# A fused attention and mixture-of-experts layer: the row pipeline rearranged, and the activation's split in the shared feed-forward

### Which function is being tuned?

```python
def _qdq(x):
    s = jnp.maximum(jnp.max(jnp.abs(x), axis=-1, keepdims=True) / 127.0, 1e-08)
    return jnp.clip(jnp.round(x / s), -127.0, 127.0) * s
def _layernorm(x, axis=-1, eps=1e-05):
    return (x - mean(x)) / jnp.sqrt(var(x) + eps)
# attention, x = _layernorm(x), 16 heads of 32
q = _qdq(x) @ _qdq(wq).T + bq
k, v = jnp.split(cond @ wkv.T + bkv, 2, axis=-1)
attn = softmax(q k^T / sqrt(32))
out = _qdq(attn v) @ _qdq(wp).T + bp
# x = x + tanh(g0) * attention ; x = x + tanh(g1) * ffn(_layernorm(x))
# ffn: grouped top-k routing (4 groups of 8 experts, 2 groups, 4 experts), capacity 128, and
shared = jax.nn.silu(x @ shared_gate) * (x @ shared_up) @ shared_down
```

### What was edited?

- The four transposed row tiles and the row scales of the next batch (`x_tiles`) are made in group 2, steps 7 to 11, no longer at the first step of group 3.
- The standard deviations come from a logarithm and an exponential, followed by one Newton step, in place of a square root and a reciprocal. The Newton step is on GpSimd for all but the last batch's output rows. Tables are named by hand at four places.
- The clip is one VectorE operation on the BF16 integers, in place of four on the FP32 rows ahead of them.
- q's high part is made by ScalarE; its scale is folded into the weight's scale.
- In the shared feed-forward, ScalarE makes the activation's high part. In blocks 0 to 5 a routing piece follows the products of its chunk and stands ahead of the low part; it stood ahead of the products before.
- Some steps are renumbered, and value tiles of group 0 come last on VectorE in their step.

```diff
-V_AT = {6: 1, 7: 2, 8: 4, 9: 5, 10: 7, 11: 8, 12: 10}
+V_AT = {6: 1, 7: 2, 8: 4, 9: 5, 10: 8, 11: 10, 12: 11}
-X_STATS, X_STD, X_RSTD, X_NORM, X_AMAX, X_SCALE = (1, 2), 3, 4, (5, 6), {6: (0, 1), 7: (2,), 8: (3,)}, 8
-X_ROUND, X_CLIP, X_INT = (9, 10), (10, 11), (11, 12)
-O_SCALE, O_ROUND, O_CLIP, O_INT, O_TURN, Y_AT = 3, (4, 5), (5, 6), (7, 8), 9, 10
-H_STD, H_RSTD, H_NORM, LATE_HEADS = 1, 2, (3, 4), 10
+X_STATS, X_STD, X_RSTD, X_NORM, X_AMAX, X_SCALE = (1, 2), 3, 6, (6, 7), {7: (0, 1), 8: (2, 3)}, 8
+X_ROUND, X_INT, X_CLIP = (9, 10), (10, 11), 12
+O_SCALE, O_ROUND, O_INT, O_CLIP, O_TURN, Y_AT = 4, (4, 5), (6, 7), 8, 9, 10
+H_STD, H_NORM, LATE_HEADS = 0, (3, 4), KT - 1
+TURN_X = (7, 8, 9, 10, 11)
...
-    return (x_tiles(nb) if ng == 0 else []) + [("q", nb, ng)]
+    return [("q", nb, ng)]
...
     if g == 2 and b + 1 < B:
         tiles += [("ctxT", b + 1, t) for t in range(KT) if CTX_AT[t] == kt]
+        tiles += [key for key, at in zip(x_tiles(b + 1), TURN_X) if at == kt]
...
-                nc.scalar.activation(std[:, :], mv[:, :, 1], ACT.Sqrt, bias=eps[:, :]).then_inc(done, 1)
+                nc.scalar.activation(log_var[:, :], mv[:, :, 1], ACT.Ln, bias=eps[:, :]).then_inc(var_logged, 1)
+                act.wait_ge(var_logged, n)
+                nc.scalar.activation(root[:, :], log_var[:, :], ACT.Exp, scale=-0.5).then_inc(done, 1)
...
+                elif kind == "q":
+                    g = key[2]
+                    wait_read(act, *key)
+                    nc.scalar.activation(q_hi[:, :], qf[:, :], ACT.Identity, bias=bq_col[:, g:g + 1]).then_inc(q_hi_ready, 1)
...
+                elif kind == "up":
+                    act.wait_ge(act_made, b * FSC + key[2] + 1)
+                    nc.scalar.copy(act_parts[0][:, key[2], :], act32[:, :]).then_inc(act_hi_ready, 1)
...
-                    V.tensor_scalar(src[:, t, :], src[:, t, :], ROUND + 127.0, ROUND - 127.0, ALU.min, ALU.max).then_inc(done, 1)
+                V.tensor_scalar(q_int[:, :, :], q_int[:, :, :], 127.0, -127.0, ALU.min, ALU.max).then_inc(done, 1)
...
-                    wait_read(dve, *key)
-                    step.mark(V.tensor_scalar(qf[:, :], qf[:, :], SCALE, bq_col[:, g:g + 1], ALU.mult, ALU.add))
-                    step.settle()
-                    step.mark(V.tensor_copy(q_hi[:, :], qf[:, :]))
-                    step.settle()
-                    V.tensor_tensor(q_lo[:, :], qf[:, :], q_hi[:, :], ALU.subtract).then_inc(q_split, 1)
+                    dve.wait_ge(q_hi_ready, group(b, g) + 1)
+                    V.scalar_tensor_tensor(out=q_lo[:, :], in0=qf[:, :], scalar=bq_col[:, g:g + 1], in1=q_hi[:, :],
+                                           op0=ALU.add, op1=ALU.subtract).then_inc(q_split, 1)
...
-                step.mark(V.tensor_copy(act_parts[0][:, c, :], act32[:, :]))
-                step.settle()
+                dve.sem_inc(act_made, 1)
+
+            def act_low_part(f, c):
+                n = f * FSC + c + 1
+                dve.wait_ge(act_hi_ready, n)
                 V.tensor_tensor(act_parts[1][:, c, :], act32[:, :], act_parts[0][:, c, :], ALU.subtract).then_inc(act_ready, 1)
...
                 for c in range(FSC):
-                    if f < B - 2:
-                        routing[c](f)
-                    elif f == B - 2:
+                    if f == B - 2:
...
                     swiglu(f, c)
+                    if f < B - 2:
+                        routing[c](f)
+                    act_low_part(f, c)
+                    if f == 0 and c == 0:
+                        o_part(B - 1, O_CLIP)
...
+            def inverse_std(n, root_ready, rstd_ready):
+
+                pool.wait_ge(root_ready, n)
+                step.settle()
+                step.carry_wait()
+                step.mark(G.tensor_scalar(newton[:, :], mv[:, :, 1], EPS, None, ALU.add))
...
+            inverse_std(1, x_root_ready, x_rstd_ready)
             for b, g, kt in steps():
+                if g == 1 and b and kt == H_STD:
+                    inverse_std(b, h_root_ready, h_rstd_ready)
                 if kt in pool_steps(group(b, g)):
                     add_probs(step_of(b, g, kt))
+                if g in (1, 2) and b + 1 < B and next_x(g, kt) == X_RSTD:
+                    inverse_std(b + 2, x_root_ready, x_rstd_ready)
```

More of the change, by code:

```diff
@@ L151, in fill_tiles @@
     if g == 0 and b:
-        tiles += [("v", b, t) for t in V_AT if V_AT[t] == kt]
         tiles += head_tiles(b - 1, GROUPS - 1) if kt == 2 else []
@@ L155, in fill_tiles @@
         tiles += [("y", b - 1, t) for t in range(TT) if min(Y_AT + t, KT - 1) == kt]
+        tiles += [("v", b, t) for t in V_AT if V_AT[t] == kt]
     if g == 1 and kt == LATE_HEADS:
@@ L343, in build @@
         mv = sb("mv", [P, TT, 2], FP32)
-        std = sb("std", [P, TT], FP32)
+        root = sb("root", [P, TT], FP32)
+        log_var = sb("log_var", [P, TT], FP32)
+        newton = sb("newton", [P, TT], FP32)
         rstd = sb("rstd", [P, TT], FP32)
@@ L498, in build @@
         x_var_ready = sem("x_var_ready")
-        x_std_ready = sem("x_std_ready")
+        x_root_ready = sem("x_root_ready")
+        var_logged = sem("var_logged")
         h_var_ready = sem("h_var_ready")
-        h_std_ready = sem("h_std_ready")
+        h_root_ready = sem("h_root_ready")
         x_rstd_ready = sem("x_rstd_ready")
@@ L508, in build @@
         o_rounded = sem("o_rounded")
-        x_clipped = sem("x_clipped")
-        o_clipped = sem("o_clipped")
+        x_integral = sem("x_integral")
+        o_integral = sem("o_integral")
         x_quantised = sem("x_quantised")
@@ L516, in build @@
         q_split = sem("q_split")
+        q_hi_ready = sem("q_hi_ready")
         stack_in = [sem(f"stack_in{j}") for j in range(GH)]
@@ L541, in build @@
         act_ready = sem("act_ready")
+        act_made = sem("act_made")
+        act_hi_ready = sem("act_hi_ready")
         out_ready = sem("out_ready")
@@ L660, in _ @@
                     if g == 0 and b:
-                        sp.wait_ge(x_quantised, (b + 1) * TT)
+                        sp.wait_ge(x_integral, (b + 1) * TT)
                         sp.dma_start(xin[:, :, :], x_v[b - 1]).then_inc(x_again, DMA)
@@ L699, in shared_weights_in @@
                 sp.dma_start(w_raw[i], src.rearrange("(c p) n -> p c n", p=P)).then_inc(shared_raw_in[i], DMA)
-            sp.wait_ge(x_quantised, B * TT)
+            sp.wait_ge(x_integral, B * TT)
             sp.dma_start(xin[:, :, :], x_v[B - 1]).then_inc(x_again, DMA)
@@ L858, in tile @@
                 elif kind == "xT":
-                    pe.wait_ge(x_quantised, (b + 1) * TT)
+                    pe.wait_ge(x_quantised, b + 1)
                     int_transposes(*key)
@@ L905, in tile @@
                 elif kind == "oiT":
-                    pe.wait_ge(o_quantised, (b + 1) * TT)
+                    pe.wait_ge(o_quantised, b + 1)
                     int_transposes(*key)
@@ L1099, in _ @@
             act.wait_ge(rounder_ready, 1)
+            nc.scalar.preload_act_table_set("exp_and_others")
             nc.scalar.activation(tanhs[:, :], tanhs[:, :], ACT.Tanh).then_inc(tanh_ready, 1)
+            nc.scalar.preload_act_table_set("natural_log_exp_and_others")
             for w, name in enumerate(("wkT", "wvT")):
@@ L1106, in _, with deviations @@
             nc.scalar.copy(gateT[:, :, :].rearrange("p c e -> p (c e)"), ps[:, 0:DC * E]).then_inc(free_of("setup", "gateT"), 1)
-            def deviations(ready, count, done):
+            def deviations(n, ready, count, done):
                 act.wait_ge(ready, count)
-                nc.scalar.activation(std[:, :], mv[:, :, 1], ACT.Sqrt, bias=eps[:, :]).then_inc(done, 1)
+                nc.scalar.activation(log_var[:, :], mv[:, :, 1], ACT.Ln, bias=eps[:, :]).then_inc(var_logged, 1)
+                act.wait_ge(var_logged, n)
+                nc.scalar.activation(root[:, :], log_var[:, :], ACT.Exp, scale=-0.5).then_inc(done, 1)
             def normalised(dst, tiles, ready, count, done):
@@ L1125, in rounded, with integers @@
                                          bias=rounder[:, 0:1]).then_inc(done, 1)
-            def integers(src, tiles, ready, count, done):
+            def integers(src, tiles, rounded_already, count, done):
                 for t in tiles:
-                    act.wait_ge(ready, count + t + 1)
+                    act.wait_ge(rounded_already, count + t + 1)
                     nc.scalar.activation(q_int[:, t, :], src[:, t, :], ACT.Identity, bias=rounder[:, 1:2]).then_inc(done, 1)
@@ L1140, in x_part @@
                     if at == X_INT[half]:
-                        integers(xin, tiles, x_clipped, b * TT, x_quantised)
+                        integers(xin, tiles, x_rounded, b * TT, x_integral)
             def o_part(b, at):
@@ L1148, in o_part @@
                     if at == O_INT[half]:
-                        integers(work, tiles, o_clipped, b * TT, o_quantised)
```

(81 more changed lines are left out.)

### What does the profiler show before the change?

One profiled execution on the slowest core, in us unless ns is written; L12 is line 12 of the kernel. 1 busy time (PEld: TensorE's weight loads), 2 busy tenths in 40 slices (PEclk: granted clock), 3 DMA queues, 4 the chain that ended last, 5 costly groups with the idle time before them and its releaser, 6 DMA issues.

```text
span 2840.5 us, 43888 instructions
## 1 busy us (share of the span) xinstructions
PE 2588.1 (91%) x14924; PEld 1093.7 (39%) x14924; DVE 2018.3 (71%) x3990; ACT 1376.8 (48%) x2468; POOL 1894.7 (67%) x1616
## 2 busy tenths in 40 slices
PE   6798999999989999999999999999999789987987
PEld 4333433333333333333333333334333234443766
DVE  5678678867886787778768877787778777772222
ACT  4156456655564566446645764575455531110111
POOL 1187777777777766867786868677768724434556
PEclk8999999999999999999999999999999899998999
DMA  4121112211221122102220321031111314326994
GB/s 144 34 55 50 33 39 79 59 24 39 79 59 24 38 79 61 41 20 85 60 51 9 101 56 39 21 97 45 39 53 24 119 62 152 121 98 199 314 260 73
DMA packets 146479, 215.63 MB, mean 76 GB/s; under 512 B 24857, under 2 KB 78105, under 8 KB 146257
## 3 DMA queue, kind: packets, MB, share of 16 engines
q1 hardware_dynamic: 130352, 195.92, 23.1%
q0 software_dynamic: 15904, 16.91, 3.3%
HBM read 126.49 MB, written 34.24 MB: 57 GB/s over the span
## 4 chain that ended last, share of the span: by engine, by line
PE 53%; DVE 19%; issue 10%; POOL 7%; DMA 6%; ACT 4%; SPq 1%; POOLq 0%; DVEq 0%; ACTq 0%
DVE piece_max L1447 9%; PE r_all L855 9%; PE o_ps L997 9%; PE r_all L884 8%; PE s_ps L981 8%; POOL prob_acc L1780 6%; PE r_all L894 6%; DMA out_rows<-probs,slot_init 4%; PE r_all L965 2%; PE sum_ps L1010 2%; ACT probs L1223 2%; PE r_all L1083 1%; PE r_all L944 1%; PE sum_ps L1018 1%; PE r_all L873 1%
## 5 line engine op out<-in xcount | busy, mean ns | idle before, releaser
L1780 POOL TENSOR_TENSOR prob_acc<-prob_acc,probs 128x512 f32<-128x512 f32 x1196 | 1501.4, 1290 | 219.2 <-ACT probs L1223 218.1
L1223 ACT ACTIVATE probs<-s_ps 128x512 f32<-128x512 f32 (+1 forms) x1664 | 935.4, 596 | 677.8 <-PE s_ps L981 619.1
L1447 DVE TENSOR_REDUCE piece_max<-r_all 128x1 f32<-128x400 f32 (+1 forms) x2048 | 1026.2, 566 | 84.2 <-PE r_all L894 79.3
L894 PE MATMUL r_all<-k_flat,q_stack 96*128 96x400 f16 (+1 forms) x2048 | 582.1, 338 | 92.3 <-DVE piece_max L1447 30.9
L981 PE MATMUL s_ps<-q_stack,k_flat 97*128 97x512 f16 (+1 forms) x1664 | 610.2, 386 | 15.1 <-ACT probs L1223 12.3
L997 PE MATMUL o_ps<-probs,v_sb 128*32 128x512 f32 (+1 forms) x3328 | 447.1, 609 | 2.3 <-ACT probs L1223 1.9
L981 PEld LDWEIGHTS s_ps<-q_stack,k_flat 97*128 97x128 f16 (+1 forms) x1664 | 159.1, 99 | 537.6 <-ACT probs L1223 365.6
L1777 POOL COPY prob_acc<-probs 128x512 f32<-128x512 f32 x128 | 72.9, 612 | 412.7 <-ACT probs L1223 407.4
L894 PEld LDWEIGHTS r_all<-k_flat,q_stack 96*128 96x128 f16 x2048 | 199.9, 98 | 370.8 <-DVE piece_max L1447 160.2
L1809 POOL DMA_INDIRECT slot_rows<-payload,slot x128 | 128.5, 1004 | 171.1 <-DVE slot L1672 108.0
L1441 DVE SCALAR_TENSOR_TENSOR k_pair<-r_all,bk_col,k_pair 128x400 f16<-128x400 f32 (+1 forms) x128 | 80.8, 633 | 150.2 <-ACT k_pair L1178 149.8
(11 more groups left out here) (267 smaller groups left out, 2970.3 us busy)
## 6 DMA issues: line engine op xcount, KB each, us to landing
k_flat<-k_pair SPq DMA_DIRECT2D x384, 100.1 KB, 2.2
ctx_raw<-in_ctx SPq DMA_DIRECT2D x96, 256.0 KB, 3.0
xin<-in_x SPq DMA_DIRECT2D x16, 1024.0 KB, 5.8
q_stack<-q_hi SPq DMA_DIRECT2D x256, 32.0 KB, 1.9
x_rows<-xin SPq DMA_DIRECT2D x8, 1024.0 KB, 4.8
h_rows<-work SPq DMA_DIRECT2D x8, 1024.0 KB, 5.0
v_sb<-x_rows SPq DMA_DIRECT2D x8, 1024.0 KB, 6.0
out_rows<-v_sb SPq DMA_DIRECT2D x8, 1024.0 KB, 5.3
```

What stands on the lines that cost most here:

```text
L894: last = nc.tensor.matmul(ps[:, 0:w], q_stack[0:KSPLIT, g % 2, j, qt * P:(qt + 1) * P], k_stack[0:KSPLIT, g % 2, j, at:at + w], start=True ...
L1223: nc.scalar.activation(probs[0:w, slot, j, :], s_ps[j % SBANKS][0:w, :], ACT.Exp).then_inc(probs_ready, 1)
L1447: V.reduce_max(piece_max[:, j * TT + qt, i:i + 1], ps[:, 0:PIECE[i]], X_AXIS).then_inc(free_of(*key), 1)
L1780: last = G.tensor_tensor(prob_acc[:, j, :], prob_acc[:, j, :], probs[:, slot, j, :], ALU.add)
```

### What were the times without the change?

| | |
|---|---|
| time, median of 3 runs | 2839.47 us (2839.05 to 2843.74) |
| the profiled execution's own time | 2842.47 us |
| its span | 2840.5 us |
| TensorE (PE) busy | 2588.1 us, 91% |
| VectorE (DVE) busy | 2018.3 us, 71% |
| GpSimd (POOL) busy | 1894.7 us, 67% |
| ScalarE (ACT) busy | 1376.8 us, 48% |
| GpSimd's additions of the exponentials (L1780) | 1196 of 1290 ns mean |
| ScalarE's table loads (L1111, L1223, L1205, L1100) | 16, 15, 2 and 1, of 1283 ns |

### What happened to the run time?

The edit saved 1.4% of the run time.

| | before | changed |
|---|---|---|
| time, median of 3 runs | 2839.47 us | 2803.63 us (2798.51 to 2806.26) |
| ratio | | 0.9864, 95% interval 0.9843 to 0.9886 |
| span of the profiled execution | 2840.5 us | 2796.5 us |

The changed kernel is 1.4% faster.

A forecast was written before the change was run, and what follows sets the result against it. It took GpSimd's 47 us plus 14 us of waiting as an attention group's floor. Boundaries -28, other attention -16, feed-forward +16 gave -28 us; less 3 us of that gain for new waits, 2814 us, range 2780 to 2846.

The forecast's parts named there:

- the batch boundaries: Start of each batch's last group: moving the row tiles out saves about 4 us at seven boundaries, about 28 us.
- all the rest of the attention: Removed square-root table loads and shorter VectorE work on q, clips and deviations: 2 us a batch, about 16 us.
- the feed-forward: Six shared feed-forward blocks lose about 2.7 us each, 16 us together; the last two change by less than 1 us.
- new waits: ScalarE waiting on GpSimd's deviations in the attention: 3 us taken off the gain.
- the three large terms: Batch boundaries -28 us, the rest of the attention -16 us, feed-forward +16 us.
- the things that it gave little: Attention: table loads and VectorE's q, clips and deviations, mostly beside GpSimd's floor; 2 us a batch allowed.
- the floor: Attention group: GpSimd's 47 us for the sum of probabilities plus 14 us waiting at its start is the least time.
- The prediction's rival: Batch boundary: row tiles only shift their 4 us a group earlier; part of the slower case, 2858 us, slower 0.20.
- The table loads: Attention: removed square-root loads mostly run beside GpSimd's floor; share the 2 us a batch with VectorE's lighter work.
- a routing piece of 4.5 us: Feed-forward: behind the product the first piece joins the chain; sixteen maxima 2.4 us, with small operations 4.5 us.
- The casts: Feed-forward: four casts of 0.45 us leave VectorE, giving back 1.8 us a block.
- Block 6: Feed-forward: one of the last two blocks, which were to change by less than 1 us.

### Why the kernel became faster, and where the prediction missed

The forecast was 2814 us, from 28 us won at the batch boundaries, 16 us for all the rest of the attention, 16 us lost in the feed-forward and 3 us for new waits. The measured 2803.6 us lies in its range, but none of the three large terms holds as it was argued, and that their sum came near is in part luck: the boundaries gave about half of their 28 us, and the rest of the attention well over twice its 16 us. In the traces the attention is 58.0 us shorter, where the terms for it made 41 us.

**The largest single gain is the output rows' clip.** With four clips on the FP32 rows and their steps put back alone, the changed kernel took 2829.2 us in place of 2803.6 us, 25.5 us more. The scale's and the integers' steps went back with the clips, so the 25.5 us belong to them together. In the trace of that run the clips stand in VectorE's queue ahead of the score maxima and take 1.0 us each on the mean; two of them took 2.0 us, the maxima behind them were late to free their bank, and TensorE stood for 1.15 us. In the attention they cost by their own length: next to none of them waited. Group 0 took 78.2 us in place of 75.9 us, and 80 us in the two of seven in which the granted clock also fell. TensorE's wait is about half of these 2.3 us; where the other half went is not shown. At the feed-forward's start it was a wait: VectorE stood for 5.07 us in front of the first clip, and the first gate product came 5.1 us later after the last sum than in the changed kernel.

The prediction named the clip among the things that it gave little, 2 us a batch for all together. The step that failed is the floor: it took GpSimd's 47 us of additions and its 14 us of waiting for the least that a group can take. The kernel before already went below it: in four of the first seven batches its group 1 took 59.3 to 59.6 us, and the one of 61 us that the floor was read from had a granted clock of 0.97. The 14 us are a wait for ScalarE's exponentials, and group 1 took 58.7 us after the change, with 10.1 us of waiting. And group 0, at 80.5 us, never stood at that floor: GpSimd was busy for 57 us of it.

**The batch boundaries: right mechanism, half the size.** The prediction let the 4 us of each boundary be won seven times. With the move of the row tiles alone the kernel took 2828.3 us against 2843.1 us, 14.8 us. The copies left the boundary, but group 2, which has both the boundary and the tiles' new place, fell by 2.5 us and not by 4 us. Group 1 rose by 0.8 us on the mean, as TensorE's granted clock fell there in six of the first seven batches, and in three before. The prediction's rival, that the tiles would only shift their 4 us into the group before, fell.

**The table loads: worth more than was allowed.** Replacing the square root alone took the kernel from 2843.1 to 2834.2 us, 8.9 us, and group 1 from 60.4 to 58.8 us on the mean; at the full clock from 59.6 to 58.8 us, the rest being three falls of the clock that did not come. The changed kernel loads a table five times and the old one 34 times, at 1283 ns each, so 29 loads are 37 us of ScalarE's time and about a quarter of it showed in the kernel's time. The Trainium skill, in "ScalarE: Activation LUTs", section "What ACT_TABLE_LOAD costs", gives about 1283 ns for a load; the trace agrees, with 1283 ns. The Trainium skill, on the same page in section "Table sets: the hidden batching unit", lists logarithm and exponential in one set; the trace agrees, with none of the five loads left in the attention loop.

**The feed-forward: the loss is there, made up otherwise.** The prediction had 2.7 us a block for six blocks, from a routing piece of 4.5 us behind the first products less 1.8 us of casts. Putting the whole feed-forward back brought the kernel to 2778.0 us, 25.7 us below the changed kernel's median; by the traces' stretches the loss is 20.4 us, 12.2 us of it for the order (it alone put back: 2787.9 us) and 8.2 us for the crossing to ScalarE. Three points:
- The first routing piece takes 3.2 us, not 4.5 us: sixteen maxima overlap and are busy for 1.2 us, where the prediction multiplied the mean of one by sixteen.
- The order's cost has a second part that the prediction did not have. TensorE now waits 2.54 us ahead of the last transposes, with the old order 1.13 us, and behind the longer wait the granted clock is 0.69 over 5.5 us, where it is 1.00 with the old order. The first down product took 4.28 us in place of 2.59 us. The one block without that fall took 38.2 us, the four others 39.9 to 41.1 us, and with the old order 37.4 us: some 8 of the order's 12.2 us are the clock's.
- The casts gave nothing back. VectorE waits for ScalarE's copy, 9.3 us in all, and with the old order a block with the copy on ScalarE takes 37.4 us and with the cast on VectorE 36.7 us. Block 6, which the prediction put at under 1 us of change, lost 5.0 us (45.1 to 50.1 us): one copy stands behind the next block's logits in ScalarE's queue, and VectorE waits 4.11 us for it.

The net 15.2 us against the forecast 16 us is luck: the loss was larger, and the rest of the change took 5.2 us from the same stretch (346.1 us before, 340.9 us with the feed-forward's part put back), by the earlier first gate product above all.

**ScalarE's waits for GpSimd's deviations**, for which the prediction took off 3 us, are in the trace: 14.2 us ahead of the normalised rows. What they cost the kernel was not tried; group 1 became shorter in spite of them.

The single terms, 25.5 + 14.8 + 8.9 - 25.7 = 23.5 us, leave some 12 of the 35.8 us without a run of their own: q's high part on ScalarE, the single clip of the input rows and the deviations on GpSimd stay open. In the traces a rest of this size stands in group 0: with the clips put back it took 78.7 us as a mean of seven, and 80.5 us in the kernel before, 12.5 us in sum. The value tiles' new steps are not among them: with the old ones the kernel took 2804.8 us. Such a sum takes the terms to be independent, and the kernel before itself took 2839.5 us beside the changed kernel and 2843.1 and 2843.2 us beside the others, so the rest is uncertain by some 4 us.

### What carries over to other kernels?

A short operation in an in-order queue costs what stands behind it, by its own length or by a wait for another engine: look for such operations in front of work that frees a buffer, and move them behind it, or make them one operation at a step where the input is long ready. Compare stretches at the same granted clock: a group that is one or two microseconds longer may have done the same work at a lower clock for a while. A piece that fills a wait costs nothing there and its full time elsewhere, so look at what an engine does during the wait before a piece is moved out of it. And handing a cast to an idle engine pays only if its answer can come back at once; look at what stands before it in that engine's queue.

### What did the hardware show that was not expected?

In stages that are otherwise dense, TensorE's clock fell for a while behind short waits: behind 2.54 us of idle time the granted clock was 0.69 over 5.5 us, a mixture of 1.2 and 2.4 GHz, and behind 1.15 us in the attention, with the FP32 clips put back, 0.63 over 4 us. With the feed-forward's new order, and its longer wait, this was frequent: in the traces of the three kernels that have it the clock fell in 13 of 15 blocks 1 to 5, in those of the five kernels with the old order in none of 25. It isn't certain to happen. In the block before the one shown, the same idle time of 2.54 us left the clock alone:

```profile
2368.35 1.06 PE L930 MATMUL r_all<-ident,ctx_lo 128*128 128x128 f32 x8 [2.54 <-DVE v_sb L1676]
2369.26 1.03 PE L973 MATMUL r_all<-ctx_hi,probs 128*128 128x512 f16 x4
```

Here four products of 512 columns take 1.03 us, and the block was the one of 38.2 us. The Trainium skill, in "TensorE: Matmul & The Clock Gate", section "What's actually happening", says that the throttled clock is the default and activity releases it; the traces here agree as far as they go, with the full clock (1.00) in dense stretches and the falls (0.69 and 0.63) behind waits.
